# The first product of a routed expert layer with its units on the partitions

## The chip, the core and the metric

One core of a Trainium2 chip runs the whole program in one launch. The metric is the device time of that launch in microseconds (us). Engines are named as the profile names them: PE is TensorE (matmuls; PEld its weight loads), DVE VectorE, ACT ScalarE, POOL GpSimd, SP SyncE, which issues most of the DMAs. Every engine takes its instructions in order; semaphores tie the engines together.

## What is computed

Two layers on x of 4 batches x 512 tokens x 128 columns: causal attention of 16 heads (A0), a mixture of 8 experts (M), rotary attention with one key head (A1), and a SwiGLU product with weights and inputs quantised to 4 bits (F). The change lies in M:

```python
# routing: hyperbolic distance of each token to 8 centroids, the two nearest, softmax over the two
h = gelu(einsum('bnd,edf->bnef', x, W1) + b1)     # d = 128, f = 512
y = einsum('bnef,efd->bned', h, W2) + b2
out = einsum('bne,bned->bnd', comb, y)            # comb: zero but for the two chosen experts
```

## The kernel before

A function, network_order, writes one list of steps for the whole program; each engine walks the list and emits its part of every step. So where a step stands in the list sets what it waits behind on each engine.

**A0.** For each batch b and group g of four heads: S (scores for the maxima, with a maximum on VectorE, L828), MP and MT (the maxima as matrices), ST (transposed scores in ten steps, each with an exponential on ScalarE, L715), PV (the product with the values, L632), OT (four transposes, L670, then a reciprocal and a product on VectorE), and for each batch ONT (L676) and WO (L682), whose result VectorE adds to x (L856). OT, ONT, WO and the routing's products share one bank, misc, which they take in order: whoever takes it waits until the last user has been read.

**Routing of a batch**, 16 steps: LN, NORM (L1135, a root on GpSimd, L1145), XT (four transposes, L1181), XH (L1186), SQ, DOT (L1192 and L1193), R0, R1, RA, RB, R2 (some 30 small VectorE operations, L1412 to L1446, and powers on GpSimd, L1465 and L1468), R3, R4, CNT, RANK (L1201), POS (27 VectorE operations in its long form, L1361 to L1389). POS gives each token and choice a place in a sorted list. SCAT, eight indirect DMAs of GpSimd (L1479), puts the rows there. Batches 0 and 1 form the first half, 2 and 3 the second. The list of a half is cut into NTL = 23 tiles of 128 rows, 46 in all. tid_i holds for each tile the column at which its expert's weights begin.

**Experts.** Tile by tile, over 49 rounds: XG loads the tile (SP); REG reads tid_i into a register of TensorE (L1210); XTT transposes the tile (L1217), and VectorE makes of it x_hi (rounded to fp32r, L1317) and x_lo (what is left, L1318); H multiplies with the tokens on the partitions, three fp32r products and the bias (L1230 to L1233); ScalarE makes the gelu (L1275); HT turns the result in four transposes (L1239), which ScalarE copies (L1280); Y is the second product, four f32 matmuls (L1251), each of which shows as two in the trace, and its bias (L1253); ScalarE copies it (L1285), SP stores it. A round k holds REG and XTT of tile k+2, H of k+1, HT of k and Y of k-1. Beside them stand the routing of batches 2 and 3, the quantisation of F's weights (QW, QV, TW), the gathering of the results (GATH on GpSimd, COMB on VectorE), and the first steps of A1.

The split of the weights, w_hi and w_lo, is made by eight steps WS in A0: a rounding copy on ScalarE (L1092) and a subtraction on GpSimd (L1097).

Of the kernel before, what the change touches and what calls it, by code (L numbers as in the profile page):

```python
# [38 lines left out]
P = 128  # L39
# [14 lines left out]
XG, YB = 4, 3  # L54
# [180 lines left out]
def network_order():  # L235
# [23 lines left out]
    weights = [("SETUP", "WS", e, 0, 0) for e in range(E)]  # L259
# [4 lines left out]
    o += merged(merged(rest[1:] + last, route[0]), merged(weights, zeros[NTL:]))  # L264
# [11 lines left out]
    def put(r, *steps):  # L276
        with_round[r] += of("M", steps)

    for r, names in enumerate((("XT",), ("XH", "SQ"), ("DOT",), ("R0",), ("R1", "RA", "RB"), ("R2", "R3"), ("R4",), ("CNT", "RANK"), ("POS",))):
        put(r, *((n, 2, 0, 0) for n in names))  # L280
    for r, names in ((0, ("LN",)), (1, ("NORM",)), (3, ("XT",)), (4, ("XH", "SQ")), (6, ("DOT",)), (7, ("R0",)), (9, ("R1", "RA", "RB")),
                     (10, ("R2", "R3")), (11, ("R4", "CNT")), (12, ("RANK",)), (13, ("POS",))):
        put(r, *((n, 3, 0, 0) for n in names))
# [21 lines left out]
    o += merged(flat(rounds[at + 14:]), of("A1", s0[:early]))  # L305
# [17 lines left out]
def network(nc, z, wqkv, wout, cent, wp, bp, w1, b1, w2, b2, wq, bq, wk, bk, wv, bv, wo, bo,  # L323
            wg, wu, wd, rope_q, rope_k, pick, out):
    ctx = ExitStack()
    with ctx:
# [64 lines left out]
        w_hi = sb("w_hi", [P, E, F], F32R)  # L391
        w_lo = sb("w_lo", [P, E, F], F32R)
# [13 lines left out]
        x_hi = sb("x_hi", [P, 2, P], F32R)  # L406
        x_lo = sb("x_lo", [P, 2, P], F32R)
# [26 lines left out]
        h_sb = pT0[:, 0:2 * F].rearrange("p (s c) -> p s c", s=2)  # L434
# [27 lines left out]
        w1i = nc.dram_tensor("w1_scratch", [E, P, F], F32).ap()  # L462
# [14 lines left out]
        M = {n: sem(n + "_m") for n in "xsplit wsplit wupper xnT xh xhT sq dot roots r_a r_b cnt rank rkd pos xtt h ge ht hT y yb acc".split()}  # L477
# [87 lines left out]
        def attention_tensor(pe, take, layer, name, b, g, u):  # L565
# [29 lines left out]
            elif name == "ST":  # L595
# [5 lines left out]
                if n == 0 and layer:  # L601
                    for read in ("hT", "yb", "xsplit"):
# [298 lines left out]
        def setup_sync(sp, name, c):  # L901
# [92 lines left out]
        def setup_vector(dve, name, c):  # L994
# [15 lines left out]
            elif name == "BROWS":  # L1010
                dve.wait_ge(ld_b, 16 * 5)
# [75 lines left out]
        def setup_scalar(act, name, c):  # L1087
            if name == "WS":

                if c == 0:  # L1090
                    act.wait_ge(ld_we, 16 * (2 * E - 2))
                act.activation(w_hi[:, c, :], w_lo[:, c, :].bitcast(F32), ACT.Copy).then_inc(M["wupper"], 1)  # L1092

        def setup_gpsimd(pool, name, c):
            if name == "WS":
                pool.wait_ge(M["wupper"], c + 1)
                nc.gpsimd.tensor_tensor(w_lo[:, c, :], w_lo[:, c, :].bitcast(F32), w_hi[:, c, :].bitcast(F32),  # L1097
                                        ALU.subtract).then_inc(M["wsplit"], 1)
            elif name == "CLEAR":
# [75 lines left out]
        def experts_tensor(pe, take, name, b, e, f):  # L1175
# [30 lines left out]
            elif name == "REG":  # L1206
# [607 lines left out]
```

## Time and profile before

| | |
|---|---|
| time, median of 3 runs | 691.34 us (689.86 to 692.58) |
| profiled execution | 691.25 us, its span 689.5 us |
| mean granted clock of TensorE, share of full speed | 0.965 |
| TensorE busy | 572.6 us, 83% of the span |
| VectorE busy | 466.6 us, 68% |
| ScalarE busy | 338.8 us, 49% |
| GpSimd busy | 222.1 us, 32% |

The profiled execution is one of the program; its span leaves out 1.75 us of its own time. Times in the rows count from the start of the span. A0 ends at about 250 us, the expert rounds run from 255.7 to about 419.

### The profile page before, as it was taken

Reading aid. Unit: us, or ns where it says so; the run is one execution under the profiler, and the core shown is the slowest. Engines: PE = TensorE matmul, PEld = TensorE weight load, DVE = VectorE, ACT = ScalarE, POOL = GpSimd, SP = SyncE. Lnnn points to the kernel's source line nnn. Section 1 sums busy time; section 2 is a strip of 40 time slices with the busy share of each in tenths; the row PEclk is TensorE's granted clock in tenths of the full one; section 3 lists DMA queues with packets and bytes.
Section 4 is the critical chain, followed back from the end, with each engine's and each line's share of the span. In section 5 each row is a group of like instructions: output and inputs, shape, how many; then the busy total and the mean of one; then the engine's idle time right before and its main releaser. Section 6 shows DMA issues by size and latency. Waiting matters only on the chain.

```text
span 689.5 us, 12847 instructions
## 1 busy us (share of the span) xinstructions
PE 572.6 (83%) x4451; PEld 389.5 (56%) x4502; DVE 466.6 (68%) x1155; ACT 338.8 (49%) x654; POOL 222.1 (32%) x224
## 2 busy tenths in 40 slices
PE   3586999989888759979988799488988999887775
PEld 1343566666555338878966566244655666445544
DVE  5589687859884625765556567957876878565981
ACT  2021667667666634435535132346656666764221
POOL 6411010222234332360454025622021102234784
PEclk9999899999999989999999899979999999999987
DMA  8527796765411131122324004203103110000001
GB/s 258 139 58 176 170 232 139 158 159 111 83 53 45 44 105 32 54 77 59 82 70 112 12 29 124 61 25 95 26 25 96 41 35 27 14 14 1 15 17 30
DMA packets 51294, 53.43 MB, mean 77 GB/s; under 512 B 6975, under 2 KB 44081, under 8 KB 51201
## 3 DMA queue, kind: packets, MB, share of 16 engines
q1 hardware_dynamic: 49185, 48.42, 27.7%
q0 software_dynamic: 2048, 4.20, 2.2%
q8 instruction: 38, 0.62, 0.4%
q14 instruction: 23, 0.19, 0.1%
HBM read 33.56 MB, written 21.10 MB: 79 GB/s over the span
## 4 chain that ended last, share of the span: by engine, by line
PE 38%; DVE 15%; POOL 4%; issue 4%; ACT 3%; DMA 1%; SPq 1%; POOLq 0%; DVEq 0%; ACTq 0%
PE ps L632 5%; PE ps L1251 5%; DVE mx L828 4%; PE ps L589 4%; PE ps L613 4%; PE ps L1535 2%; PE ps L1239 2%; PE ps L658 2%; PE ps L592 2%; PE ps L616 1%; ACT pT L715 1%; PE ps L1230 1%; DVE xn L1145 1%; PE ps L1232 1%; PE ps L1233 1%
## 5 line engine op out<-in xcount | busy, mean ns | idle before, releaser
L828 DVE TENSOR_REDUCE mx<-ps 128x2 f32<-128x1024 f32 (+2 forms) x192 | 196.0, 1040 | 66.2 <-PE ps L592 65.3
L715 ACT ACTIVATE pT<-ps 128x512 f32<-128x512 f32 x320 | 182.9, 596 | 53.2 <-PE ps L616 49.7
L592 PE MATMUL ps<-mask_qk,identb 128*128 128x128 bf16 (+2 forms) x352 | 87.4, 248 | 3.6 <-DMA stB<-max_scratch 1.1
L616 PE MATMUL ps<-mask_kq,identb 128*128 128x128 bf16 (+1 forms) x320 | 81.5, 255 | 4.3 <-issue 2.4
L632 PE MATMUL ps<-pT,vA 128*32 128x512 f32 (+3 forms) x1024 | 77.0, 435 | 1.4 <-ACT pT L715 1.4
L613 PE MATMUL ps<-stB,kA 128*128 128x384 bf16 (+3 forms) x241 | 56.1, 301 | 11.1 <-ACT pT L715 10.7
L589 PE MATMUL ps<-kA,stA 128*128 128x384 bf16 (+3 forms) x245 | 54.6, 304 | 8.6 <-DVE mx L828 8.4
L589 PE MATMUL ps<-stA 128*128 128x384 bf16 (+3 forms) x247 | 55.7, 306 | 7.0 <-DMA stA<-stack_scratch 3.5
L613 PE MATMUL ps<-stB 128*128 128x384 bf16 (+3 forms) x240 | 55.8, 300 | 5.5 <-ACT pT L715 4.3
L632 PEld LDWEIGHTS ps<-pT,vA 128*32 128x32 f32 x1024 | 40.1, 110 | 31.3 <-issue 20.1
L1275 ACT ACTIVATE pT<-ps 128x512 f32<-128x512 f32 x46 | 27.4, 595 | 60.8 <-PE ps L1233 60.7
L1251 PE MATMUL ps<-w_sb,pT 128*128 x368 | 50.3, 281 | 0.8 <-ACT pT L1285 0.8
L1251 PEld LDWEIGHTS ps<-w_sb,pT 128*128 128x128 f32 x368 | 46.2, 197 | 1.9 <-issue 1.8
L756 ACT ACTIVATE oT<-ps 128x512 f32<-128x512 f32 x32 | 19.1, 597 | 48.7 <-PE ps L632 48.7
L613 PEld LDWEIGHTS ps<-stB,kA 128*128 128x128 bf16 x256 | 21.6, 100 | 37.4 <-ACT pT L715 25.3
L589 PEld LDWEIGHTS ps<-stA 128*128 128x128 bf16 x256 | 24.1, 100 | 28.2 <-issue 11.9
L589 PEld LDWEIGHTS ps<-kA,stA 128*128 128x128 bf16 x256 | 23.7, 100 | 26.9 <-DVE mx L828 10.2
L616 PEld LDWEIGHTS ps<-mask_kq,identb 128*128 128x128 bf16 x320 | 31.7, 99 | 11.1 <-issue 1.6
L613 PEld LDWEIGHTS ps<-stB 128*128 128x128 bf16 x256 | 22.2, 99 | 27.4 <-ACT pT L715 14.9
L592 PEld LDWEIGHTS ps<-mask_qk,identb 128*128 128x128 bf16 x352 | 35.3, 100 | 2.4 <-issue 0.6
L722 ACT ACTIVATE mrow<-ps 12x512 bf16<-12x512 f32 x32 | 18.6, 580 | 28.4 <-PE ps L640 28.2
L869 POOL TENSOR_TENSOR part<-q,part 128x512 bf16<-128x512 f32 x8 | 9.2, 1163 | 61.7 <-ACT part L746 61.7
(300 smaller groups left out, 1134.0 us busy)
## 6 DMA issues: line engine op xcount, KB each, us to landing
stA<-stack_scratch SPq DMA_DIRECT2D x48, 192.0 KB, 3.3
stB<-stack_scratch SPq DMA_DIRECT2D x48, 192.0 KB, 4.1
stack_scratch<-part SPq DMA_DIRECT2D x12, 384.0 KB, 3.1
stack_scratch<-part SPq DMA_DIRECT2D x12, 256.0 KB, 3.3
pairs_scratch<-b1r SPq DMA_DIRECT2D x46, 64.0 KB
pT<-pairs_scratch SPq DMA_DIRECT2D x46, 64.0 KB, 1.9
outs_scratch<-pT SPq DMA_DIRECT2D x46, 64.0 KB, 1.5
w_lo<-w_scratch SPq DMA_DIRECT2D x8, 256.0 KB, 3.8
```

The lines of the kernel that those rows point to most:

```text
L589: pe.matmul(ps[:, bank, at:at + w], stA[:, 0, h, qb * P:w], kk[:, 0:w], start=(at == 0), stop=False)
L592: last = pe.matmul(diagonal, identb[:], mask_qk[:].unsqueeze(1).broadcast_to([P, per, P]), start=False, stop=True)
L613: last = pe.matmul(bank[:, at:at + w], kk[:, kb * P:(kb + 1) * P], stB[:, 0, h, kb * P:T], start=(at == 0), stop=False)
L616: last = pe.matmul(blocks, identb[:], mask_kq[:].unsqueeze(1).broadcast_to(blocks.shape), start=False, stop=True)
L632: last = pe.matmul(ps[VW * j:VW * (j + 1), O_BANK, kb * P:T], vA[:, kb, g * HG + j if layer == 0 else 0, :], pT[:, g % 2, j, off:off + w], ...
L658: pe.matmul(misc[0:m, :], w[:], xnT[:], start=True, stop=True).then_inc(a[name.lower()], 1)
L715: act.activation(dst_, src, ACT.Exp, scale=SCALE).then_inc(a["ex"], 1)
L722: act.activation(mrow[32 * (g % 2):32 * (g % 2) + 3 * HG, :], misc[0:3 * HG, :], ACT.Copy).then_inc(a["negm"], 1)
L756: act.activation(oT[:], ps[:, O_BANK, :], ACT.Copy).then_inc(a["oTs"], 1)
L828: nc.vector.tensor_reduce(mx[:, g % 2, qb, heads[0]:heads[0] + nh], src, AX.X, ALU.max).then_inc(a["maxd"], 1)
L1251: pe.matmul(o, hT[:, n % 2, c * P:(c + 1) * P], w2e[:, bass.ds(tiles[n] + c * D, D)], start=(c == 0), stop=False)
L1275: act.activation(h_sb[:, n % 2, :], ps[:, S_BANK[1] + n % 2, :], ACT.Gelu).then_inc(M["ge"], 1)
```

## The change

**First product.** w1 is kept once, in f32 (w1_sb). A new step W on VectorE reads tid_i of the tile into a register and copies the tile's 128x512 weights to one of WR = 2 fixed places (wr). H is four f32 matmuls with 128 columns of wr stationary and the transposed tile (x_t) moving, so that the 512 units lie on the partitions in four pieces of 128. HT and its copy go. The gelu is made in four pieces of 128x128, each with its column of b1T as the bias operand; BIAS makes b1T for a half, by four products of b1 with the tiles' one-hot rows. XTT is copied once, to one of four places (x_t), and alternates between two banks; the tile is mostly transposed one round earlier. Y of tile k stands in round k; there are 48 rounds. W of a tile waits for H of the tile two before.

**Setup.** The copy of w1 within DRAM and the WS steps go. LOADE loads w1 itself.

**Order.** XT, XH, SQ and DOT of batch 1 move up into the last steps of batch 2's attention, R0 to POS of batch 1 to before WO of batch 2, batch 2's routing up to CNT into the tail of A0, SCAT of batch 1 between it. XG, W of tile 0 and BIAS stand before the last PV. Batch 2's RANK and POS stand in rounds 2 and 3, batch 3's routing in rounds 2 to 12, one step or a few in each.

The core of the diff:

```diff
-    for k in range(-2, last + 1):
+    for k in range(-2, last):
+            o += [("W", n, 0, 0) for n in range(WR - 1)]
+        elif k + WR < last:
+            o.append(("W", k + WR, 0, 0))
         if k + 2 < last:
-            o += [("REG", k + 2, 0, 0), ("XTT", k + 2, 0, 0)]
+            o.append(("REG", k + 2, 0, 0))
+        o += [("XTT", n, 0, 0) for n in range(last) if k == max(n - 2 - (2 <= n % NTL), -2)]
         if 0 <= k + 1 < last:
             o.append(("H", k + 1, 0, 0))
-        if 0 <= k < last:
-            o.append(("HT", k, 0, 0))
-        if k >= 1:
-            o.append(("Y", k - 1, 0, 0))
+        if k >= 0:
+            o.append(("Y", k, 0, 0))
...
-    o += merged(rest3, route[1][:3] + scatter[0][:2])
-    late = 5 * len(steps0[B]) // 8
-    o += merged(of("A0", steps0[B][:late]), merged(route[1][3:], scatter[0][2:]))
-    o += merged(of("A0", steps0[B][late:]) + of("A0", steps0[B + 1]), route[2][:2] + scatter[1]) + setup("LOADX", "LOADF")
+    o += merged(rest3, route[1][:6] + scatter[0][:4])
+    third = steps0[B].index(("WO", B - 2, 0, 0)) + 1
+    o += merged(of("A0", steps0[B][:third]), merged(route[1][6:], scatter[0][4:]))
...
+    sent = rounds[0][:XG + WR - 1] + of("M", [("BIAS", 1, 0, 0)])
+    o += merged(of("A0", steps0[B][third:]), placed) + sent + setup("LOADX")
+    pv, ot, ont, wo = of("A0", steps0[B + 1])
+    o += [pv, ot] + rounds[0][XG + WR - 1:] + [ont] + rounds[1] + [wo]
...
-                act.activation(w_hi[:, c, :], w_lo[:, c, :].bitcast(F32), ACT.Copy).then_inc(M["wupper"], 1)
-                nc.gpsimd.tensor_tensor(w_lo[:, c, :], w_lo[:, c, :].bitcast(F32), w_hi[:, c, :].bitcast(F32),
-                                        ALU.subtract).then_inc(M["wsplit"], 1)
...
-                pe.matmul(bank, x_hi[:, n % 2, :], whi, start=True, stop=False)
-                pe.matmul(bank, x_hi[:, n % 2, :], wlo, start=False, stop=False)
-                pe.matmul(bank, x_lo[:, n % 2, :], whi, start=False, stop=False)
-                pe.matmul(bank, hot[:, hf, k:k + 1].broadcast_to([P, P]), b1r[:], start=False, stop=True).then_inc(M["h"], 1)
+                pe.wait_ge(M["wr"], n + 1)
                 for c in range(FC):
+                    last = pe.matmul(ps[:, S_BANK[1] + n % 2, c * P:(c + 1) * P], wr[:, n % WR, c * P:(c + 1) * P],
+                                     x_t[:, n % XT_, :], start=True, stop=True)
...
-                act.activation(h_sb[:, n % 2, :], ps[:, S_BANK[1] + n % 2, :], ACT.Gelu).then_inc(M["ge"], 1)
+                for c in range(FC):
+                    ins = act.activation(hT[:, n % 2, c * P:(c + 1) * P], ps[:, S_BANK[1] + n % 2, c * P:(c + 1) * P], ACT.Gelu,
+                                         bias=b1T[:, hf, c, k:k + 1])
...
-                if n >= 2:
-                    dve.wait_ge(M["h"], n - 1)
-                link(v, v.tensor_copy(x_hi[:, n % 2, :], turned))
-                v.tensor_tensor(x_lo[:, n % 2, :], turned, x_hi[:, n % 2, :].bitcast(F32),
-                                ALU.subtract).then_inc(M["xsplit"], 1)
+                if n >= XT_:
+                    dve.wait_ge(M["h"], n - XT_ + 1)
+                v.tensor_copy(x_t[:, n % XT_, :], turned(n)).then_inc(M["xT"], 1)
+            elif name == "W":
+                if n >= WR:
+                    dve.wait_ge(M["h"], n - WR + 1)
+                at = dve.value_load(tid_i[0:1, hf, k:k + 1], min_val=0, max_val=(E - 1) * F)
+                v.tensor_copy(wr[:, n % WR, :], w1_sb[:].rearrange("p e f -> p (e f)")[:, bass.ds(at, F)]).then_inc(M["wr"], 1)
```

The order on TensorE around PV of batch 2, group 2 (L632, in the new numbering L641), with the transposes of batch 1's normalised rows (from w_sb). Before:

```order
L640 MATMUL ps<-identb,mpart 12x128 x4
L632 MATMUL ps<-pT,vA 32x512 x4
L632 MATMUL ps<-pT,vA 32x384 x4
...
L613 MATMUL ps<-stB 128x512
L616 MATMUL ps<-mask_kq,identb 128x128
L1181 MATMUL ps<-ident,w_sb 128x128 x4
```

Now:

```order
L649 MATMUL ps<-identb,mpart 12x128 x4
L1176 MATMUL ps<-ident,w_sb 128x128 x4
L641 MATMUL ps<-pT,vA 32x512 x4
L641 MATMUL ps<-pT,vA 32x384 x4
L641 MATMUL ps<-pT,vA 32x256 x4
L641 MATMUL ps<-pT,vA 32x128 x4
```

The transposes have moved from behind the product and three score steps to ahead of them.

The order on VectorE around the add of WO of batch 2 (128x512 into x), with POS of batch 1, which begins with rank<-rank,e and ends with tid_i. Before:

```order
L1454 COPY share<-two 128x4 x2
L856 TENSOR_TENSOR x<-ps,x 128x512
L1305 TENSOR_TENSOR counted<-chosen 128x32
L847 RECIPROCAL rec<-ps 128x16
L848 TENSOR_TENSOR on_all<-ps,rec 128x4x32
L1308 COPY rank<-ps 128x32
L1309 TENSOR_REDUCE e<-ps 128x8
L1361 TENSOR_TENSOR rank<-rank,e 128x32
```

Now:

```order
L1466 COPY share<-two 128x4 x2
L1305 TENSOR_TENSOR counted<-chosen 128x32
L1308 COPY rank<-ps 128x32
L1309 TENSOR_REDUCE e<-ps 128x8
L1373 TENSOR_TENSOR rank<-rank,e 128x32
...
L1401 TENSOR_SCALAR tid_i<-tid 128x23
L865 TENSOR_TENSOR x<-ps,x 128x512
L1130 BN_STATS stats<-x 128x6 x4
```

The add has moved from ahead of CNT, RANK and POS of batch 1 to behind them.

The order on VectorE in the expert rounds, where the last of R2, then R4 and CNT of batch 3 stand. Now:

```order
L1458 SCALAR_TENSOR_TENSOR two<-two 128x8
L1327 TENSOR_LOAD tid_i
L1327 ISA x2
L1328 ISA
L1328 COPY wr<-w_sb 128x512
L1317 COPY x_t<-ps 128x128
L1461 TENSOR_TENSOR two<-two 128x8
```

Each round begins with the register load, the copy of the weights and the copy of a transposed tile; before, a cast to x_hi and a subtraction to x_lo stood there.

## Rows read from the trace of the kernel before

**Rows 1.** The page's busy time, share of the span and instructions: TensorE

```profile
PE 572.6 (83%) x4451; PEld 389.5 (56%) x4502; DVE 466.6 (68%) x1155; ACT 338.8 (49%) x654; POOL 222.1 (32%) x224
```

**Rows 2.** Stretches: length, busy time PE, PEld, DVE, ACT, POOL, clock, DMA.

```profile
175.00:196.00 21.00, 16.19 (x156) 11.12 (x160) 18.82 (x50) 13.04 (x25) 5.09 (x4) 1.00 0.34 74
244.00:256.00 12.00, 6.05 (x55) 3.85 (x44) 2.58 (x9) 1.71 (x3) 2.13 (x3) 0.81 0.46 134
302.00:306.00 4.00, 4.00 (x18) 3.52 (x17) 0.58 (x2) 1.19 (x2) 3.08 (x4) 0.59 0.13 39
309.00:347.00 38.00, 37.91 (x278) 34.38 (x277) 20.64 (x60) 20.50 (x46) 12.03 (x13) 1.00 0.27 74
382.00:419.00 37.00, 33.52 (x210) 25.26 (x212) 19.95 (x36) 13.57 (x29) 7.17 (x6) 0.92 0.10 29
```

**Rows 3.** Timeline of TensorE, one round: start, duration, instruction, tiles, count.

```profile
308.63 0.48 PE L1230 MATMUL ps<-w_hi,x_hi 128*128 x1
...
309.65 0.60 PE L1239 MATMUL ps<-ident,pT 128*128 128x128 f32 x4
310.08 1.06 PE L1251 MATMUL ps<-w_sb,pT 128*128 x8
310.90 0.31 PE L1253 MATMUL ps<-b2r,hot 128*128 128x128 f32 x1
...
311.09 0.47 PE L1230 MATMUL ps<-w_hi,x_hi 128*128 x1
```

**Rows 4.** Groups by line and form: count, busy us, mean ns, idle before.

```profile
L1318 DVE TENSOR_TENSOR x_lo<-ps,x_hi 128x128 fp32r<-128x128 f32 x46 | 13.4, 291 | 1.6
...
L1285 ACT ACTIVATE pT<-ps 128x128 f32<-128x128 f32 x46 | 12.7, 276 | 17.5 <-PE ps L1253 17.5
...
L980 DVE TENSOR_SCALAR rq<-rq 128x512 f32<-128x512 f32 x4 | 1.7, 427 | 0.1
```

**Rows 5.** Line of the register load, TensorE: ns least/median/most, first and last start.

```profile
L1210 PEldq TENSOR_LOAD <-tid_i x46: 296/309/572, 249.3 to 405.2; - x46
```

**Rows 6.** Timeline of TensorE in the tail of A0; idle time before, and releaser.

```profile
195.72 2.32 PE L632 MATMUL ps<-pT,vA 128*32 128x512 f32 x29
...
200.42 0.66 PE L1181 MATMUL ps<-ident,w_sb 128*128 128x128 f32 x4 [0.72 <-DVE w_sb L1145]
...
225.05 0.63 PE L670 MATMUL ps<-ident,oT 128*128 128x128 f32 x4 [1.39 <-DVE x L856]
...
227.37 2.36 PE L632 MATMUL ps<-pT,vA 128*32 128x512 f32 x32
...
243.39 2.36 PE L632 MATMUL ps<-pT,vA 128*32 128x512 f32 x32 [0.69 <-ACT pT L715]
```

**Rows 7.** Timeline of VectorE: R1 to R2 and POS of batch 1, first and last.

```profile
214.68 0.17 DVE L1415 TENSOR_SCALAR r<-r 128x4 f32<-128x4 f32 x1 [1.24 <-POOL r L1465]
...
220.86 0.17 DVE L1446 SCALAR_TENSOR_TENSOR two<-two 128x8 f32<-128x8 f32 x1
...
227.21 0.19 DVE L1361 TENSOR_TENSOR rank<-rank,e 128x32 f32<-128x32 f32 x1
...
233.79 0.18 DVE L1389 TENSOR_SCALAR tid_i<-tid 128x23 int32<-128x23 f32 x1
```

**Rows 8.** Timeline of TensorE: first matmul of H of tiles 1, 14, 15, 31.

```profile
258.86 0.48 PE L1230 MATMUL ps<-w_hi,x_hi 128*128 x1
...
302.11 0.49 PE L1230 MATMUL ps<-w_hi,x_hi 128*128 x1
...
306.18 0.48 PE L1230 MATMUL ps<-w_hi,x_hi 128*128 x1
...
346.51 0.48 PE L1230 MATMUL ps<-w_hi,x_hi 128*128 x1
```

**Rows 9.** Timeline of VectorE: an operation beside L1097, one beside L1479.

```profile
182.07 1.20 DVE L837 SCALAR_TENSOR_TENSOR mrest<-mx,mpart 128x16 f32<-128x16 f32 x1
...
308.94 0.46 DVE L979 TENSOR_SCALAR pT<-pT 128x384 int32<-128x384 int32 x1
```

More of the change, by code:

```diff
@@ L53 @@
 NTL = 2 * TH + E - 1
-XG, YB = 4, 3
+XG, YB, XT_, WR = 4, 3, 4, 2
 I = 352
@@ L276, in put @@
     def put(r, *steps):
[L277 to L283, printed above, removed]
+        with_round[r] += [step if step[0] == "M" else ("M", *step) for step in steps]
@@ L284, in network_order @@
+    put(2, *route[2][14:15])
+    put(3, *route[2][15:])
+    for r, names in enumerate((("LN",), ("NORM",), ("XT",), ("XH", "SQ"), ("DOT",), ("R0",), ("R1", "RA", "RB"), ("R2", "R3"), ("R4", "CNT"),
+                               ("RANK",), ("POS",))):
+        put(r + 2, *((n, 3, 0, 0) for n in names))
+    with_round[4] += setup("LOADF")
     for m in range(2 * NB):
-        put(9 + m * 5 // 8, pairs("SCAT", 2, m, 9 + m * 5 // 8))
-        put(14 + m * 3 // 4, pairs("SCAT", 3, m, 14 + m * 3 // 4))
+        put(4 + m * 5 // 8, pairs("SCAT", 2, m, 4 + m * 5 // 8))
+        put(13 + m // 2, pairs("SCAT", 3, m, 13 + m // 2))
@@ L287, in network_order @@
+    put(18, ("BIAS", 3, 0, 0))
     for m, step in enumerate(quant):
         with_round[16 + 2 * m] += step
-    at = NTL + 3
+    at = NTL + 2
     for m in range(2 * NB):
-        put(at + m // 2, pairs("GATH", 0, m, at + m // 2))
-        put(at + 4 + m * 3 // 4, pairs("GATH", 1, m, at + 4 + m * 3 // 4))
-    put(at + 5, *(("COMB", 0, t, 0) for t in range(NB)))
+        put(at + m // 2, pairs("GATH", 0, m, at + 1 + m // 2))
+        put(at + 4 + m * 3 // 4, pairs("GATH", 1, m, at + 5 + m * 3 // 4))
@@ L294, in network_order @@
+    put(at + 6, *(("COMB", 0, t, 0) for t in range(NB)))
     for r, names in enumerate((("LN", "NORM"), ("XT", "Q"), ("QS", "QH"), ("K", "QM"), ("KS", "SPLITQ"), ("KH", "LOADA"), ("KM", "V"))):
-        with_round[at + 6 + r] += of("A1", [step for n in names for step in first1 if step[:2] == (n, 0)])
-    for t, r in enumerate((10, 11, 11, 12)):
+        with_round[at + 7 + r] += of("A1", [step for n in names for step in first1 if step[:2] == (n, 0)])
+    for t, r in enumerate((11, 12, 12, 13)):
@@ L297, in network_order @@
         put(at + r, ("COMB", 1, t, 0))
-    for r, n in ((12, "LN"), (13, "NORM")):
+    for r, n in ((13, "LN"), (14, "NORM")):
         with_round[at + r] += of("A1", [(n, 1, 0, 0)])
-    o += flat(rounds[r] + with_round[r] for r in range(at + 14))
+    o += flat(rounds[r] + with_round[r] for r in range(2, at + 15))
     early = steps1[0].index(("S", 0, 2, 0))
@@ L304, in network_order @@
     s0 = [step for step in steps1[0] if step not in moved]
-    o += merged(flat(rounds[at + 14:]), of("A1", s0[:early]))
+    o += merged(flat(rounds[at + 15:]), of("A1", s0[:early]))
     o += of("A1", s0[early:early + 2]) + gather[2] + of("A1", s0[early + 2:])
@@ L476, in network @@
         setup = {n: sem(n) for n in ("su_cent", "su_bank", "su_took", "su_wq",)}
-        M = {n: sem(n + "_m") for n in "xsplit wsplit wupper xnT xh xhT sq dot roots r_a r_b cnt rank rkd pos xtt h ge ht hT y yb acc".split()}
+        M = {n: sem(n + "_m") for n in "xT wr xnT xh xhT sq dot roots r_a r_b cnt rank rkd pos bias b1T xtt h ge y yb acc".split()}
         R = {n: sem(n + "_r") for n in "xs xq hb xnT gu si hh hq ht hqT dn done".split()}
@@ L601, in attention_tensor @@
                 if n == 0 and layer:
-                    for read in ("hT", "yb", "xsplit"):
+                    for read in ("yb", "xT"):
                         pe.wait_ge(M[read], HALVES * NTL)
@@ L1210, in experts_tensor @@
                 tiles[n] = pe.value_load(tid_i[0:1, hf, k:k + 1], min_val=0, max_val=(E - 1) * F)
+            elif name == "BIAS":
+                hf = b // 2
+                pe.wait_ge(M["pos"], b + 1)
+                take(M["b1T"], hf + 1)
+                for c in range(FC):
+                    last = pe.matmul(misc[:, c * NTL:(c + 1) * NTL], b1r[:, c * P:(c + 1) * P].bitcast(F32), hot[:, hf, :].bitcast(F32),
+                                     start=True, stop=True)
+                last.then_inc(M["bias"], 1)
```

84 lines of the change are left out of this document (38 added, 46 removed).

## The prediction

> **What bounds the kernel now.** I read the page's busy lines first, then busy time and clock in stretches, then one expert round row by row, then the engine that the change loads more, VectorE, and last the rows ahead of the first expert round. TensorE is busy 572.6 us of a span of 689.5 [rows 1]. Between 309 and 347 us it has work for 37.91 of 38 us at full clock, VectorE for 20.64 and ScalarE for 20.50 [rows 2]: the expert rounds are TensorE's there. One round runs from the first matmul of H at 308.63 to the next one's at 311.09, 2.46 us [rows 3]: 1.02 us to the transposes of HT (309.65), 0.43 of HT, 0.82 of the second product (310.08 to 310.90), and 0.19 of bias and the tile's own transpose. In a plain round VectorE has only a cast and a subtraction, 0.29 us each [rows 4], but all its other blocks share those rounds. Ahead of them the span is not TensorE's: from 175 to 196 us VectorE is busy 18.82 of 21 us, and from 244 to 256 TensorE has work for 6.05 of 12 [rows 2].
>
> All sums stand against the profiled execution, 691.25 us (span 689.5 and 1.75 around it). The median of the runs is 691.34, so nothing has to be shifted.
>
> **TensorE's round.** H becomes four f32 matmuls of 128 columns with the weights stationary, the form of the second product; its four take 0.82 [rows 3], and I take 0.87 for H. HT (0.43) goes. The round becomes 0.10 + 0.87 + 0.96 = 1.93 us, 0.53 less; over 46 tiles that is 24 us, if nothing else becomes late. ScalarE loses the copy of HT and makes the gelu in four pieces: by its 276 ns for 128x128 [rows 4], 1.2 to 1.5 us with a bias operand and some overlap, and with the copy of Y 1.5 to 1.8. That stays under 1.93, so I cost it at nothing; without overlap it would be even with TensorE.
>
> **VectorE's round.** The subtraction goes. Step W comes: a register load and a copy of 128x512 f32. The copy is bounded by 427 ns, a one-input operation of that size within SBUF [rows 4], and 0.61, the 0.46 us that 384 columns took beside work on GpSimd, scaled [rows 9]; I take 0.43. The load takes 309 ns on TensorE's sequencer, with two small steps behind it [rows 5]. TensorE has work queued over it; W's copy needs the register itself, so on VectorE it is bare but for what the operation before it covers: 0 to 0.8 us, I take 0.5. With the transposed tile's copy (0.29) a round costs VectorE 1.22 us of 1.93, where it was 0.6 of 2.46. So 0.7 is left for other blocks where 1.85 was. Only two weight copies are held ahead, so about 1.6 us of lateness is covered.
>
> **The routing in the rounds.** Its blocks have their lengths in the tail of A0 [rows 7]: R1 to R2 from 214.68 to 221.03, 6.35 us; POS from 227.21 to 233.97, 6.76. After the change rounds 2 to 12 hold RANK and POS of batch 2 (0.4 + 6.8) and the whole routing of batch 3: R1 to R2 6.35, POS 6.8, and some 5 us that I estimate for LN, NORM, the copy of DOT, R0, R4, CNT and RANK, small operations of 0.17 to 0.35 us like those of rows 7. That is 25.3 us. With twelve rounds of 1.22 (14.6) VectorE has 39.9 us from H of tile 1 to H of tile 13, where TensorE needs 23 and some 4 for routing. VectorE is the bound there. I add 3 us for waits between its pieces and for GpSimd's powers, and three plain rounds of 1.93: tile 1 to tile 16 takes 48.7. Before, it took 308.63 - 258.86 = 49.8 [rows 3, 8], with batch 2's routing in it. So of the 8 us that TensorE saves there, 1.1 remain (bounds -5 and +4).
> From tile 16 to tile 31 it took 346.51 - 308.63 = 37.9 [rows 3, 8]. Fifteen rounds of 1.93 are 29. The blocks of the weights' quantisation and of COMB, each of some 2 to 3 us by the size of their operations, exceed what is covered, seven times by about 1: 36, or 1.9 less (bounds -8 and +1).
> Behind it the rounds are half filled beside the first attention steps of layer 2; from 382 to 419 TensorE is busy 33.52 of 37 us [rows 2]. Only a fraction of 14 x 0.53 counts there: I take 1.7 less (bounds -7 and +3).
>
> **The tail of A0.** This is where the routing has gone. On TensorE the transposes of batch 1's normalised rows (L1181) now stand ahead of PV of batch 2, group 2. That PV began at 195.72; the transposes could not begin before 200.42, since NORM ends only then [rows 6]. In order, TensorE has nothing that it may do in between: 3.6 us of work (PV and three score steps) is pushed behind. Of the routing's products only DOT is now ahead of the next PV too, where it came after it, so PV of batch 3, group 0 comes about 4 us late. POS of batch 1 is put ahead of the add of WO 2 on VectorE. The attention's next transposes use the bank that this add empties: before, they waited 1.39 us for it and began at 225.05 [rows 6]. Now R1 to POS, 19.3 us from 214.68 to 233.97 with the add in it [rows 7], begins at about 211.6, so the add ends at 231, and those transposes begin 6 us late. The routing of batch 2 then needs LN, GpSimd's root and NORM (some 4.3) ahead of its transposes, and these stand ahead of the next PV: 236.1 in place of 227.37. With XH and DOT of batch 2 inside (about 2 us of it bare) the last PV begins at 254.2 in place of 243.39 [rows 6]. Against that, the scatter of batch 1 no longer holds up the first tile: before, TensorE had half of the time from 244 to 256 free for it [rows 2]. Now the first H waits for the last PV and its two transposes (5.4 from the PV's start): 259.6, and H of tile 1, with WO 3 between, at 262.4 against 258.86 [rows 8]: +3.5 (bounds -5 and +6).
>
> **The split removed.** The eight copies and subtractions leave ScalarE and GpSimd. In the busy stretch, VectorE's operation at 182.07 took 1.20 us, beside one of the subtractions [rows 9], where small operations take 0.17 [rows 7]; it is the largest of four such meetings behind 155 us, which add up to 2.45, all where VectorE is the bound. Worth 2.4 (bounds 0 and 3.2). Start of the experts, net: +1.1. The DRAM copy of w1 had all of A0 to land: nothing.
>
> **The new copies beside GpSimd.** The operation at 308.94, beside an indirect DMA of GpSimd, took 0.46 us [rows 9], where 0.36 would do by the 427 ns of 512 columns [rows 4]; I add 0.1 for some ten copies, +1.0 (bounds 0 and 3.5). The Trainium skill's page SBUF — State Buffer, section "SBUF: two separate sides", says that GpSimd and a VectorE copy of f32 within SBUF take one port pair as an exclusive lock, so that the loser waits for the whole instruction; the row of 1.20 us agrees, that of 0.46 much less, and by the rule the time would be that of rival 4.
>
> **Sum:** 691.25 + 1.1 - 1.1 - 1.9 - 1.7 + 1.0 = 688.7, say **689**.
>
> **Rivals.**
> 1. The register load is hidden on VectorE and the blocks' waits overlap. Twelve rounds at 0.75 instead of 1.22 give 5.6 less, the later rounds some 3: **680**. For it: the load itself is short [rows 5]. Against it: the copy needs the address.
> 2. The tail is not late, because NORM and POS land earlier than I place them: the 3.5 us go, and part of the free time before 256 with them: **684**. Against it: both orders stand in the programs.
> 3. Slower: the pauses cost clock. After a POS on VectorE, H of tile 14 began late, at 302.11; the granted clock was 0.59 from 302 to 306 [rows 2], half level (1.2 GHz) for most of it, and the round took 306.18 - 302.11 = 4.07 us [rows 8], 1.6 more than 2.46; from 244 to 256 it was 0.81 [rows 2]. The change makes about five further pauses of 3 us and more (three in the tail, two POS in the rounds): 5 x 1.6 = 8, **697**. It decides from pauses as long as the one before 302. Against it: from 175 to 196 TensorE idled 4.8 of 21 us and kept a clock of 1.00 [rows 2].
> 4. Copies wait for whole GpSimd operations: GpSimd is busy 12.03 of 38 us [rows 2]; 46 copies x 0.32 x 0.48 (half an operation) = 7 us, half of it where VectorE is the bound: **692**.
> 5. The gain of H doesn't come, because a matmul that brings new weights each time takes twice what the second product shows: 1.74 instead of 0.87, which some 17 rounds of TensorE's then lose: **703**. Against it: the second product brings new weights each time as well.
>
> **How the numbers follow.** The sum's case 0.34 (685.5 to 692.5 by itself); rival 1 0.24, rival 2 0.12, rival 3 0.20, rival 4 0.05, rival 5 0.05. A measurement of this kernel can tell about 0.5%, 3.5 us. Faster by more: 0.08 of the sum's case, 0.23 and 0.10 of the first two, 0.41. Slower by more: 0.02 + 0.18 + 0.02 + 0.05 = 0.27. Within: 0.32. The range takes rivals 1 and 3 with some 3 to 4 us of their own and leaves out rival 5: 676 to 700.
>
> **What would show it.** Right: rounds of about 1.93 us where VectorE has only W and the tile's copy; TensorE's idle time in the first dozen rounds ended by W's copy; W's copy near 0.43 us with about 0.5 idle ahead of it; a wait of 4 us ahead of the moved transposes, one on the add of WO 2, and the first H at 257 (259.6 less the split's 2.4). Wrong: plain rounds above 2.2 us, W's copy with next to no idle time ahead, or an H of tile 0 before 253. The largest doubts are the 0.5 us of the register load and the 25 us of blocks.

## The result and the profile after

The changed kernel takes 707.3 us (median of 10 runs, 704.33 to 709.4) against 691.93 us: 1.0215 times as long, 95% interval 1.0192 to 1.0239. The forecast was 689 us, within 676 to 700, with 0.27 for slower. It is slower, by 15 us.

The profiled execution took 709.32 us, 2.0 above the median; its span is 707.6 us, 18.1 more than before (689.5). Where they lie, by the start of H of four tiles (first matmul of H in the timeline of TensorE):

| | first H | tile 16 | tile 31 | tile 45 | end of span |
|---|---|---|---|---|---|
| before | 255.7 | 308.6 | 346.5 | 412.6 | 689.5 |
| after | 269.9 | 324.3 | 360.1 | 432.0 | 707.6 |
| later by | 14.2 | 15.7 | 13.6 | 19.4 | 18.1 |

So the loss is there before the first expert tile is computed; the crowded first rounds give 1.5 more, the plain rounds take back 2.1, and the rounds beside layer 2's attention lose 5.8.

The page's busy line after stands against [rows 1]:

```profile
PE 570.4 (81%) x4467; PEld 391.8 (55%) x4518; DVE 470.4 (66%) x1157; ACT 333.8 (47%) x738; POOL 213.1 (30%) x216
```

TensorE's busy time has hardly fallen, although a round's products are shorter. One cause shows in the clock of the stretches (columns as in [rows 2], the clock third from the right):

```profile
194.00:204.00 10.00, 5.58 (x41) 2.42 (x43) 3.81 (x14) 2.01 (x4) 1.26 (x2) 0.66 0.01 3
239.00:253.00 14.00, 12.64 (x84) 7.35 (x85) 1.27 (x7) 6.77 (x12) 7.25 (x8) 0.74 0.09 29
...
309.00:322.00 13.00, 8.00 (x50) 7.75 (x49) 7.04 (x29) 3.37 (x14) 5.02 (x5) 0.74 0.17 52
322.00:364.00 42.00, 38.04 (x331) 36.97 (x330) 27.05 (x77) 22.95 (x89) 15.26 (x16) 1.00 0.28 80
...
390.00:432.00 42.00, 29.87 (x190) 23.27 (x190) 25.86 (x51) 10.50 (x34) 7.02 (x7) 0.84 0.10 24
```

And the waits that come ahead of the slow stretches, from the timeline of TensorE after (idle time and its releaser in brackets), against [rows 6]:

```profile
198.26 1.12 PE L1176 MATMUL ps<-ident,w_sb 128*128 128x128 f32 x4 [4.55 <-DVE w_sb L1140]
...
234.80 0.63 PE L679 MATMUL ps<-ident,oT 128*128 128x128 f32 x4 [4.43 <-DVE x L865]
238.78 1.12 PE L1176 MATMUL ps<-ident,vraw 128*128 128x128 f32 x4 [2.43 <-DVE vraw L1140]
240.47 3.28 PE L641 MATMUL ps<-pT,vA 128*32 128x512 f32 x32
253.64 3.52 PE L641 MATMUL ps<-pT,vA 128*32 128x512 f32 x32
262.65 2.36 PE L641 MATMUL ps<-pT,vA 128*32 128x512 f32 x32
267.39 0.63 PE L679 MATMUL ps<-ident,oT 128*128 128x128 f32 x4 [2.37 <-DVE b1T L1331]
...
315.94 0.55 PE L1234 MATMUL ps<-x_t,wr 128*128 128x128 f32 x1 [5.00 <-DVE wr L1328]
```

Each of the moved pieces has its wait: the transposes of batch 1 wait for NORM, the attention's transposes for the add of WO 2 behind POS, the transposes of batch 2 for NORM again. The four transposes took 0.66 us before [rows 6] and take 1.12 here, PV 3.28 and 3.52 us where it took 2.36: half clock (1.2 GHz). In [rows 2] only the hole ahead of the first tile (0.81) and the end of the POS stall (0.59) were far below full clock. The mean of 0.74 from 239 to 253 us hides that the clock fell twice; in stretches of 2 us:

```profile
236.00:238.00 2.00, 0.35 (x2) 0.00 (x0) 0.89 (x4) 1.04 (x2) 1.65 (x3) 0.50 0.48 139
240.00:242.00 2.00, 2.00 (x11) 0.55 (x13) 0.00 (x0) 1.13 (x2) 1.42 (x2) 0.50 0.23 74
244.00:246.00 2.00, 1.96 (x11) 0.82 (x10) 0.00 (x0) 2.00 (x5) 0.00 (x0) 1.00 0.00 0
246.00:248.00 2.00, 1.22 (x9) 0.80 (x9) 0.46 (x2) 1.77 (x5) 1.72 (x2) 1.00 0.00 0
250.00:252.00 2.00, 2.00 (x11) 1.47 (x10) 0.37 (x2) 0.40 (x1) 0.58 (x1) 0.50 0.10 33
256.00:258.00 2.00, 1.71 (x28) 0.86 (x21) 1.18 (x7) 0.76 (x2) 0.00 (x0) 0.99 0.00 0
```

The first half-clock stretch begins just behind the wait of 4.43 us and holds the one of 2.43. The second, in which PV at 253.64 ran, follows no wait above 0.62 us.

The plain rounds are as short as forecast. Tile 30 to tile 31 (columns as in [rows 3]):

```profile
358.05 1.06 PE L1234 MATMUL ps<-x_t,wr 128*128 128x128 f32 x8
358.94 1.06 PE L1247 MATMUL ps<-w_sb,pT 128*128 x8
359.75 0.31 PE L1249 MATMUL ps<-b2r,hot 128*128 128x128 f32 x1
360.00 0.30 PE L1223 MATMUL ps<-ident,pT 128*128 128x128 f32 x1
360.13 0.56 PE L1234 MATMUL ps<-x_t,wr 128*128 128x128 f32 x3
```

358.05 to 360.13 is 2.08 us, where [rows 3] has 2.46; six of the fifteen rounds from tile 16 to tile 31 take 1.98 to 2.10. Three of the others hold a wait for W, 1.6 us in all.

### The profile page after: what moved, and what is told of

It is laid out like the page before. It is cut to its first block, busy times and chain, and to the rows that moved or that the text cites. A ratio compares the mean times of both kernels' runs of the same rounds, so it can differ in the third digit from the quotient of the medians.

```text
span 707.6 us, 12970 instructions
## 1 busy us (share of the span) xinstructions
PE 570.4 (81%) x4467; PEld 391.8 (55%) x4518; DVE 470.4 (66%) x1157; ACT 333.8 (47%) x738; POOL 213.1 (30%) x216
## 4 chain that ended last, share of the span: by engine, by line
PE 28%; DVE 14%; POOL 5%; issue 4%; ACT 4%; DMA 1%; DVEq 1%; POOLq 0%; SPq 0%; ACTq 0%
PE ps L641 5%; DVE mx L837 4%; PE ps L622 3%; PE ps L598 3%; PE ps L1234 2%; PE ps L1547 2%; PE ps L667 2%; PE ps L1247 2%; PE ps L601 1%; PE ps L625 1%; ACT pT L724 1%; DVE xn L1140 1%; POOL q L884 1%; DVE x L1338 1%; PE ps L1570 1%
## 5 line engine op out<-in xcount | busy, mean ns | idle before, releaser
L724 ACT ACTIVATE pT<-ps 128x512 f32<-128x512 f32 x320 | 183.0, 596 | 64.6 <-PE ps L625 61.0
L1278 ACT ACTIVATE pT<-ps,b1T 128x128 f32<-128x128 f32 x184 | 52.3, 367 | 75.0 <-PE ps L1234 74.3
L641 PE MATMUL ps<-pT,vA 128*32 128x512 f32 (+3 forms) x1024 | 80.1, 448 | 0.8 <-ACT pT L724 0.8
L598 PE MATMUL ps<-kA,stA 128*128 128x384 bf16 (+3 forms) x245 | 54.7, 304 | 14.4 <-DVE mx L837 14.2
L1234 PE MATMUL ps<-x_t,wr 128*128 128x128 f32 x368 | 55.5, 299 | 11.8 <-DVE wr L1328 11.7
L622 PE MATMUL ps<-stB 128*128 128x384 bf16 (+3 forms) x240 | 57.3, 309 | 4.6 <-ACT pT L724 3.5
L1234 PEld LDWEIGHTS ps<-x_t,wr 128*128 128x128 f32 x368 | 50.3, 211 | 15.9 <-issue 15.6
L641 PEld LDWEIGHTS ps<-pT,vA 128*32 128x32 f32 x1024 | 40.2, 112 | 33.9 <-issue 23.8
L1247 PE MATMUL ps<-w_sb,pT 128*128 x368 | 53.0, 291 | 2.2 <-ACT pT L1285 2.2
L1247 PEld LDWEIGHTS ps<-w_sb,pT 128*128 128x128 f32 x368 | 49.0, 207 | 2.9 <-issue 2.7
```

What stands on the lines that cost most here:

```text
L598: pe.matmul(ps[:, bank, at:at + w], stA[:, 0, h, qb * P:w], kk[:, 0:w], start=(at == 0), stop=False)
L622: last = pe.matmul(bank[:, at:at + w], kk[:, kb * P:(kb + 1) * P], stB[:, 0, h, kb * P:T], start=(at == 0), stop=False)
L641: last = pe.matmul(ps[VW * j:VW * (j + 1), O_BANK, kb * P:T], vA[:, kb, g * HG + j if layer == 0 else 0, :], pT[:, g % 2, j, off:off + w], ...
L724: act.activation(dst_, src, ACT.Exp, scale=SCALE).then_inc(a["ex"], 1)
L1234: last = pe.matmul(ps[:, S_BANK[1] + n % 2, c * P:(c + 1) * P], wr[:, n % WR, c * P:(c + 1) * P], x_t[:, n % XT_, :], start=True, stop=True)
L1247: pe.matmul(o, hT[:, n % 2, c * P:(c + 1) * P], w2e[:, bass.ds(tiles[n] + c * D, D)], start=(c == 0), stop=False)
```

## The experiments

Theory A: the moved routing makes the tail of A0 late, by waits of TensorE. Theory B: the product itself costs the time, by W on VectorE. Theory C: the pauses cost clock. All ratios are against the kernel before, timed on the same chip.

**1. The two halves of the change, apart.** The new product with the order of before:

```diff
-    o += merged(rest3, route[1][:6] + scatter[0][:4])
-    third = steps0[B].index(("WO", B - 2, 0, 0)) + 1
+    o += merged(rest3, route[1][:3] + scatter[0][:2])
+    late = 5 * len(steps0[B]) // 8
...
+    o += merged(of("A0", steps0[B][late:]) + of("A0", steps0[B + 1]), route[2][:2] + scatter[1]) + setup("LOADX", "LOADF")
+    o += rounds[0][:XG + WR - 1] + of("M", [("BIAS", 1, 0, 0)]) + rounds[0][XG + WR - 1:]
...
```

The rest of the edit puts the routing of batches 2 and 3 back into the rounds where it stood.

> The new product with the order of before (routing of batch 1 and 2, and the rounds' routing, where they stood; no step W of it changed). Theory A, the moved routing makes the tail of A0 late: the first H comes back from 269.9 us to 253 to 257; batch 2's routing is in the rounds again, where VectorE is the bound, which gives some 8 us back; total about 701 us. Theory B, the product itself costs the time (VectorE bound through W): the total stays at 705 or more, with the first H early and the rounds longer by the same amount.

And the product of before with the order of the change, the same lines the other way round in the kernel before:

> The product of before (split weights, three passes) with the order of the change. Theory A: the first H at about 270 us, 14 to 16 later than before, of which the rounds, freed of batch 2's routing, give some 5 back; total about 702 us. Theory B: the order alone is neutral, 690 to 693 us.

Measured: the new product with the old order 692.38 us, 1.0006 (0.9978 to 1.0035); the old product with the new order 701.92 us, 1.0149 (1.0122 to 1.0175). The order loses 10 us with the old product and 15 with the new one; the product gains or loses nothing by itself. First H at 251.3 and 271.3 us; the second kernel is where A had it. Theory A holds for the loss, and A's figure of 701 us for the first kernel was too high: batch 2's routing in the rounds cost less than the 8 us I gave it (first H to tile 16 55.2 us, 54.4 in the changed kernel). The old product does gain from rounds without that routing, 48.3 us against 52.9, and so loses only 10.

| first H | tile 16 | tile 31 | tile 45 | span | kernel |
|---|---|---|---|---|---|
| 251.3 | 306.5 | 342.5 | 412.7 | 687.9 | new product, old order |
| 271.3 | 319.5 | 357.5 | 423.6 | 700.4 | old product, new order |

In this execution the new product with the old order starts 4.4 us earlier than before and has lost that again by tile 45 (161.4 us from the first H, against 156.9).

**2. The waits of the tail, one by one.** In the changed kernel, steps moved in the list and nothing else:

```diff
+    move(("M", "XT", 1, 0, 0), ("A0", "ST", 2, 3, 4))
+    move(("M", "XH", 1, 0, 0), ("A0", "S", 3, 3, 3))
+    move(("M", "SQ", 1, 0, 0), ("M", "XH", 1, 0, 0))
+    move(("M", "DOT", 1, 0, 0), ("A0", "S", 3, 3, 5))
```

> The changed kernel with XT, XH, SQ and DOT of batch 1 moved back behind PV of batch 2, group 2 (XT behind three score steps, as before); nothing else. Theory A: the wait of 4.55 us ahead of the transposes goes, with the half clock behind it; the first H 4 to 6 us earlier, total 702 to 704 us. Theory B: no change, 706 to 708.

```diff
+    move(("M", "POS", 1, 0, 0), ("M", "LN", 2, 0, 0))
```

> The changed kernel with POS of batch 1 moved behind the add of WO of batch 2 and LN of batch 2 on VectorE; nothing else. Theory A: the wait of 4.43 us for the bank goes; the transposes of batch 2 then wait for NORM behind POS, so half of the gain stays: first H 2 to 4 us earlier, total 703 to 706 us. Theory B: no change, 706 to 708.

Measured: 697.96 us, 1.008 (1.0052 to 1.0108), first H at 261.0, and 704.67 us, 1.0199 (1.0146 to 1.0252), first H at 269.5. The first move gives back 9.3 us of 15, about twice what the wait of 4.55 holds: the half clock behind it goes too (1.00 from 190 to 204 us, where the changed kernel has 0.76). The second comes out 2.6 us lower, which the intervals do not tell from nothing, and 0.4 at the first H. The bank's wait is gone there, but the next one has grown by as much (timeline of TensorE of this kernel), and the next PV begins at 240.50 where it began at 240.47:

```profile
229.39 0.63 PE L685 MATMUL ps<-ident,oT 128*128 128x128 f32 x4 [0.22 <-DVE x L871]
...
238.82 1.12 PE L1182 MATMUL ps<-ident,vraw 128*128 128x128 f32 x4 [8.20 <-DVE vraw L1146]
```

So both, and batch 2's transposes four score steps later as well:

```diff
+    move(("M", "XT", 2, 0, 0), ("A0", "ST", 3, 2, 4))
+    move(("M", "XH", 2, 0, 0), ("A0", "ST", 3, 2, 6))
+    move(("M", "SQ", 2, 0, 0), ("M", "XH", 2, 0, 0))
```

> The changed kernel with all three: XT to DOT of batch 1 behind PV of batch 2, group 2; POS of batch 1 behind the add of WO of batch 2 and LN of batch 2; XT, XH and SQ of batch 2 four score steps later, behind PV of batch 3, group 1. Theory A, the tail's loss is these three waits and the half clock behind them: the first H at 253 to 258 us where the changed kernel had 269.9, total 690 to 695 us. If the mere work of the routing in the tail costs (its products and VectorE blocks), the first H stays above 259 and the total above 696.

Measured: 699.53 us, 1.0096 (1.0062 to 1.013), first H at 262.2: no better than the first move alone. My theory of three waits that can be moved away fell here. Timeline of TensorE of this kernel:

```profile
223.37 0.63 PE L692 MATMUL ps<-ident,oT 128*128 128x128 f32 x4 [0.22 <-DVE x L878]
...
225.44 2.36 PE L654 MATMUL ps<-pT,vA 128*32 128x512 f32 x32
...
232.80 1.12 PE L1189 MATMUL ps<-ident,vraw 128*128 128x128 f32 x4 [3.34 <-DVE vraw L1153]
...
245.91 3.40 PE L654 MATMUL ps<-pT,vA 128*32 128x512 f32 x32
```

The wait for the bank has shrunk to 0.22 us, but POS has only changed its place: NORM of batch 2 now stands behind it, and the transposes wait 3.34 us all the same. From PV at 225.44 to the next at 245.91 it takes 20.5 us, where the kernel before took 8.2 (227.37 to 235.60). The wait explains 3.3 of the 12.3 more; the granted clock is 0.75 from 222 to 240 us and 0.71 from 240 to 254.

The last step takes batch 2's routing out of the tail, and leaves batch 1's where it was moved:

```diff
-    for n, step in enumerate(route[2][:14]):
-        placed += [step] + [next(turn) for _ in range(2 * (n in (0, 2, 4, 6)))]
+    placed = route[2][:2] + list(turn)
...
```

The rest of the edit puts the routing of batches 2 and 3 back into the rounds, as in the first experiment; the moves of batch 2's steps are gone.

> three_waits_moved with batch 2's routing (XT to POS) and the rounds' routing where they stood before the change; batch 1's stays ahead as moved there. The transposes of batch 2, which in three_waits_moved still waited 3.34 us and left TensorE at half clock (granted clock 0.71 to 0.75 from 222 to 254 us), are then out of the tail. Theory A: the first H at 252 to 256 us, total 690 to 694 us, as p_new_order_old. If batch 1's routing ahead costs by itself: first H at 258 or more, total 695 or more.

Measured: 688.4 us, 0.9945 (0.9916 to 0.9973), first H at 247.5, better than either theory said. Its stretches of the tail:

```profile
222.00:240.00 18.00, 13.89 (x126) 6.94 (x128) 9.47 (x45) 12.01 (x23) 8.88 (x10) 1.00 0.18 49
240.00:254.00 14.00, 10.71 (x90) 7.38 (x89) 5.40 (x22) 6.52 (x13) 1.80 (x4) 1.00 0.38 110
```

Full clock throughout. So batch 2's routing in the tail, against the same routing in the rounds, costs 11 us (699.53 to 688.4). What stays of the new order is worth 4 (692.38 to 688.4), once XT stands behind PV and POS behind the add: batch 1's routing ahead, and with it the first loads, the first W and BIAS ahead of the last PV. Which of them gives the 4 us no run separates.

**3. What W costs on VectorE.** On the new product with the old order: W from a constant address, without the register load. This kernel leaves out the choice of the tile's expert, so it stands for the time alone.

```diff
-                at = dve.value_load(tid_i[0:1, hf, k:k + 1], min_val=0, max_val=(E - 1) * F)
-                v.tensor_copy(wr[:, n % WR, :], w1_sb[:].rearrange("p e f -> p (e f)")[:, bass.ds(at, F)]).then_inc(M["wr"], 1)
+                v.tensor_copy(wr[:, n % WR, :], w1_sb[:, n % E, :]).then_inc(M["wr"], 1)
```

> p_new_order_old (the new product with the order of before) with W copying from a constant address, expert n mod 8 for tile n, so without the register load; the first product then uses other weights than the tile's, and the sizes and all else stay. Theory A, VectorE is the bound through W, and the load is bare at about 0.4 us: the stretches from the first H to tile 16 and from tile 31 to 45 get shorter by 4 to 8 us together, total 685 to 689 us. Theory B, the load is hidden: 691 to 693 us.

W taken from VectorE altogether, the load and a DMA on SyncE, four places:

```diff
+                at = sp.value_load(tid_i[0:1, hf, k:k + 1], min_val=0, max_val=(E - 1) * F)
+                sp.dma_start(wr[:, n % WR, :], w1_sb[:].rearrange("p e f -> p (e f)")[:, bass.ds(at, F)]).then_inc(ld_wr[n % WR], 16)
...
-                pe.wait_ge(M["wr"], n + 1)
+                pe.wait_ge(ld_wr[n % WR], 16 * (n // WR + 1))
```

> p_new_order_old with W taken from VectorE: SyncE reads the register and a DMA within SBUF copies the tile's 128x512 weights, four places held instead of two. Theory A, VectorE is the bound through W: first H to tile 45 takes 140 to 148 us instead of 161, total 672 to 681 us. Theory C, the granted clock and the attention beside the rounds bind: 686 to 692 us. If the DMA's latency binds, it is slower than 692.

And three places instead of two (WR = 3):

> p_new_order_old with three places for the copied weights instead of two, W one tile further ahead. Theory A', long blocks on VectorE (POS 6.8 us) are what delays TensorE, and more lateness covered saves 1 to 3 us: 689 to 691 us. If VectorE's sum per stretch binds: 692 us as it is.

Measured: 686.1 us, 0.9907 (0.9874 to 0.994); 679.94 us, 0.9825 (0.9755 to 0.9894); 684.61 us, 0.9914 (0.9885 to 0.9944). All three say that W on VectorE is what holds up the new product. In stretches:

| first H to tile 16 | 16 to 31 | 31 to 45 | kernel |
|---|---|---|---|
| 52.9 | 37.9 | 66.1 | before |
| 55.2 | 36.0 | 70.2 | new product, old order |
| 50.5 | 33.7 | 72.8 | no register load |
| 52.2 | 33.1 | 71.4 | three places |
| 46.0 | 37.8 | 63.9 | W by SyncE |

The load costs 4.7 us of the crowded rounds and 2.3 of the plain ones; from tile 31 on its kernel is 2.6 longer, where I had expected a gain. Three places did better than either expectation had it: they take no work from VectorE, and yet TensorE's wait for W in the crowded rounds goes from 7.0 us to nothing; in its place its wait for the counts of the routing (counted) grows from 1.9 to 5.8. So VectorE is not full there (in the new product with the old order it is busy for 35.79 of the 55 us from 251 to 306, with 5.7 of bare load); what costs is that steps for which TensorE waits stand late behind its blocks. The groups of W and H from 251 to 306 us, first of the new product with the old order, then of the kernel with W on SyncE (count, busy us, mean ns, idle time before and releaser):

```profile
L1226 PE MATMUL ps<-x_t,wr 128*128 128x128 f32 x128 | 20.6, 312 | 7.2 <-DVE wr L1320 7.0 <-ACT pT L1270 0.2
...
L1320 DVE COPY wr<-w_sb 128x512 f32 x16 | 7.3, 458 | 8.9 <-issue 5.7 <-PE ps L1226 2.4 <-DVE r L1435 0.7
```

```profile
L1237 PE MATMUL ps<-x_t,wr 128*128 128x128 f32 x152 | 22.7, 297 | 1.4 <-DMA wr<-w_sb 1.4
```

VectorE idles 8.9 us ahead of 16 copies, 5.7 of it "issue", which is the bare load; TensorE waits 7.0 us for W. With SyncE it is 1.4. The rounds beside layer 2's attention (tile 31 on) gain only where W leaves VectorE: 63.9 us against 70.2. Neither the load nor a third place changes it there, which points to the copies among the attention's maxima; which of the two orders it (the copy's own time or the place of the maxima behind it) these runs don't separate.

From tile 16 to 31 W on SyncE is slower than on VectorE. Timeline of SyncE and of TensorE in that kernel:

```profile
328.30 0.50 SPq L1166 DMA_DIRECT2D wr<-w_sb  x1
328.85 0.59 SPq L1169 DMA_DIRECT2D outs_scratch<-pT  x1
329.48 0.45 SPq L1156 DMA_DIRECT2D pT<-pairs_scratch  x1
330.88 0.50 SPq L1166 DMA_DIRECT2D wr<-w_sb  x1
```

```profile
331.82 0.33 PE L1226 MATMUL ps<-ident,pT 128*128 128x128 f32 x1 [0.67 <-DMA pT<-pairs_scratch]
```

Three issues of about 0.5 us and the register load make SyncE's round some 2.6 us (328.30 to 330.88), and the tile's own load comes late: from tile 16 to 31 TensorE waits 4.7 us for it, against 1.3 with W on VectorE. Two mixtures follow from that, by a function that says which tiles go by SyncE, `n % 2 == 0` and `n < 16 or n > 30`, with four places:

> The order of before, W of even tiles by SyncE's DMA, of odd tiles by VectorE, four places. Theory: with SyncE alone the plain rounds became SyncE's (its three DMA issues a round, 37.8 us from tile 16 to 31 against 36.0), with VectorE alone the crowded rounds are VectorE's; by turns each has half: tile 16 to 31 in 32 to 34 us, first H to tile 16 in 46 to 49, total 674 to 680 us. If the copies on VectorE still bind the crowded rounds: 682 to 685.

> The order of before, W by SyncE for tiles 0 to 15 and from 31 on, by VectorE for tiles 16 to 30, four places. If the bounds add up by stretch (46.0 + 33 + 24.0 + 39.9 from the first H to tile 45): total 674 to 677 us. If the lateness is carried on from one stretch to the next: 678 to 681.

Measured: 684.41 us, 0.9879 (0.9848 to 0.991), and 678.81 us, 0.9782 (0.9744 to 0.982). The second has the lowest median of this study, 2.2% below before, but its interval does not tell it from W on SyncE alone. Its total is the one that its second expectation gives; that carried lateness is the cause isn't shown, as its first stretch, with nothing ahead of it, is already longer than with SyncE alone (48.4, 33.8, 67.2). By turns (50.1, 34.9, 68.3) the time is where its second reading has it, the copies on VectorE still binding the crowded rounds.

**4. Clock in the rounds.** Four idle products a round (nobody reads what they give) into an unused bank, behind Y of tiles 0 to 14, on the new product with the old order:

```diff
+                if n < 15:
+                    for _ in range(4):
+                        pe.matmul(ps[:, S_BANK[0], :], identb[:], identb[:].unsqueeze(1).broadcast_to([P, NB, P]), start=True, stop=True)
```

> p_new_order_old with four idle bf16 products of 128x512 into an unused bank behind Y of tiles 0 to 14, some 0.9 us of extra TensorE work a round in the stretch where TensorE waits for VectorE. Theory C, the pauses cost clock: the granted clock from 251 to 306 us rises from 0.85 to 0.95 or more and the stretch does not get longer, or gets 1 to 4 us shorter; total 688 to 693 us. Theory A, VectorE alone binds: the clock rises and the time does not fall. If neither has room, the 13 us of extra work show: 698 or more.

Measured: 696.54 us, 1.0085 (1.0049 to 1.0121). The same stretch without and with them, each line of its own kernel:

```profile
251.00:306.00 55.00, 44.99 (x328) 42.20 (x327) 35.79 (x163) 23.94 (x81) 21.61 (x21) 0.85 0.17 49
```

```profile
251.00:306.00 55.00, 48.79 (x365) 41.07 (x364) 34.74 (x160) 23.11 (x78) 19.44 (x19) 0.97 0.16 45
```

The clock rose from 0.85 to 0.97, and the first H to tile 16 took 59.6 us instead of 55.2. So in the rounds nothing is gained by a higher clock that is bought with idle products, and TensorE still waits 5.9 us for W, against 7.0: theory C as I had put it falls there. The idle products are 13 us of work by my estimate and some of them lie on the path, so what the low clock by itself costs is not shown. In the tail, where TensorE and the exponentials have a chain to work off, half clock does cost: that is argued from the stretches and from the first move's 9.3 us for a wait of 4.55, and no kernel held the waits with the clock kept up.

## Why the prediction was wrong

**The tail of A0** is the step that failed. The term was +3.5 us at H of tile 1 (bounds -5 and +6), and +1.1 with the split; it should have been 16 or 17. Measured against the new product with the old order, H of tile 1 is at 273.4 instead of 254.1, +19.3, of which about 2.6 were there already at 182 us (PV of batch 2, group 1, at 182.1 and 179.5) and belong to the execution. The waits came where they were forecast: the transposes ahead of PV (a wait of 4 us forecast, 4.55 seen), the add of WO 2 behind POS (the bank's wait from 1.39 to 4.43), the transposes of batch 2. What they cost was not. Against the forecast's own times, less 2.4 for the split, PV of batch 3, group 1 came 6.8 us late (240.5 instead of 233.7), the last PV 10.9 and the first H 12.7. Three things were left out. The clock: rival 3 has this mechanism, with rows for it, but I counted its pauses as 1.6 us each and kept them out of the sum; by the mean clock (0.66 from 194 to 204 us, 0.74 from 239 to 253) the two stretches lost 3.4 and 3.6 us of work. The products of batch 2's routing, which ran in part at half clock: PV of batch 3, group 1 to 2 took 13.2 us where I had 8.2 + 2. And BIAS, which I costed at nothing: its copy stands behind R3, R4, CNT and the first W on VectorE, and the last transposes of A0 waited 2.37 us for it at 267.39. How much of the 16 or 17 is waiting and how much half clock stays open. I had named the register load and the blocks in the rounds as the largest doubts; the loss came from neither.

**The split removed** was forecast at 2.4 us (bounds 0 and 3.2), and these runs don't show it to be wrong. In this one execution of the new product with the old order, PV of batch 2, group 2 began 4.7 us earlier than before (190.9 instead of 195.6). Over the profiled executions of the seven kernels that have this product and order it is 2.1 to 4.7, and part of that lies ahead of A0's first PV (76.4 to 79.1, 79.2 before). Counted from the first PV it is 1.3 to 3.0.

**TensorE's round**: 1.98 to 2.10 us in the six plainest rounds; forecast 1.93, in a sum whose 0.10 + 0.96 stands in no row (the rows give 0.82 + 0.19, and with 0.87 for H 1.88). It came out 0.05 to 0.17 over the forecast, and rival 5 fell.

**VectorE's round**: W's copy 427 ns in the median (forecast 0.43); the load bare: 18.2 us of idle time ahead of 46 copies, 5.0 of it a wait for H, against 2.0 us without the load, so about 0.3 each (forecast 0.5). It is not hidden, and rival 1 fell. What did not hold is that VectorE binds the crowded rounds by its sum.

**The rounds**: tile 1 to 16 took 50.9 us (324.3 - 273.4) against a forecast of 48.7, tile 16 to 31 35.8 against 36. That the first came so near is in part luck. I had 39.9 us of VectorE's work from tile 1 to tile 13; it took 42.5, but VectorE was busy for 26.5 of them, and the rest is its own waiting, some 11 us of it for TensorE's products and 3.4 for the bare loads. POS of batch 3 held TensorE for 5.00 us ahead of 315.94, and from 309 to 322 us the clock was 0.74. Behind tile 31 I took 1.7 less; it is 5.8 more. I argued there from TensorE's busy share alone, and VectorE's maxima of the next attention, which share those rounds, were not in the sum. TensorE's wait for them between tile 31 and tile 45, before and after:

```profile
L589 PE MATMUL ps<-kA,stA 128*128 128x384 bf16 (+3 forms) x26 | 7.0, 342 | 5.0 <-DVE mx L828 5.0
L598 PE MATMUL ps<-kA,stA 128*128 128x384 bf16 (+3 forms) x30 | 7.5, 328 | 10.8 <-DVE mx L837 10.8
```

**GpSimd and the copies**: 1.0 us forecast; in the new product with the old order the copies have a mean of 453 ns against a median of 427, 46 x 0.026 = 1.2 us in all. Of its 15 copies that lay beside an indirect DMA of GpSimd, four took 0.48 to 0.64 us and the others 0.43, so rival 4's 7 us did not come. The Trainium skill's page SBUF — State Buffer, section "SBUF: two separate sides", has the loser wait for the whole instruction; one copy that began 0.06 us into an elementwise operation of 1.04 us on GpSimd agrees (1.26 us, in the kernel without the register load), most copies beside indirect DMAs do not.

**The sum, rewritten** from the traces of before and after (rival 2, a tail that is not late, fell with its first term): +14.6 to H of tile 1, +1.1 to tile 16, -2.1 to tile 31, +5.8 to tile 45, -1.3 behind it: +18.1, the difference of the spans.

## What to carry to other kernels

A step that is moved ahead brings its wait with it: on an in-order engine, ask for each moved instruction when its input is ready, and what stands behind it that could have run. Work taken from the bound engine pays only as far as the next engine has room in the same rounds, so look, stretch by stretch, at what stands ahead of the new work on the next engine, and at engines that have little to do there: here SyncE could copy the weights in the crowded rounds better than VectorE, and in the plain rounds worse. Where several moves come in one change, time each alone: what was left of the new order was worth 4 us, and batch 2's routing in the tail had cost 11.

## What the runs showed of the hardware that was not expected

The granted clock of TensorE fell without a long pause. In the changed kernel it was at half level from about 236 to 242 us, just behind a wait of 4.43 us and through one of 2.43, back at full clock from 244 to 248, and at half level again at 250 and up to 256 us, although TensorE had idled for no more than 0.62 us at a time since the wait of 2.43 and was busy for 1.96 and 1.22 of the 2 us stretches ahead. In the kernel before, four transposes that had waited 0.72 us ran at full clock. The Trainium skill's page TensorE: Matmul & The Clock Gate, section "Part 1: The HAM clock gate", tells of the two levels, 1.2 and 2.4 GHz; the rows agree: 1.12 us against 0.66 for the same four transposes.

A register load on VectorE was bare by about 0.3 us for each tile (18.2 us of idle time ahead of 46 copies with it, 5.0 of them a wait for H; 2.0 without), while TensorE, which in the kernel before makes the same load a round ahead of its use, shows no idle time by it.
